# The router's product moved into the offset rows' matmul rounds, in a fused deformable convolution and expert layer

### What does this kernel compute?

```python
def _gn(v, G=32, eps=1e-5): ...            # normalize by image and group of 8 channels
def _L0_conv_ref(x, w_off, w_deform):
    offsets = _offset_conv(x, w_off)       # 3x3 convolution, 256 -> 18 channels: dy, dx of 9 taps
    return _deform_conv(x, offsets, w_deform)  # 4 corners per tap, blended, then 9 x 256 -> 256
def _L1_conv_ref(x, Wr, We, Ws, top_k):
    t = x.transpose(0, 2, 3, 1).reshape(n, c)
    probs = jax.nn.softmax(t @ Wr, axis=-1)    # router, 256 -> 4
    vals, idx = jax.lax.top_k(probs, top_k)    # top_k = 1
    ...
    return routed + shared                     # the chosen expert's product plus a shared one
x = x + _L0_conv_ref(_gn(x), ...)
x = x + _L1_conv_ref(_gn(x), ..., 1)
```

### Which lines change?

In the two steps with table and expert work, the router's two products (one for each half of the channels) join the offset rows of a patch as units 18 and 19 of the five rounds, with the router's weights beside the offset weights (`woff`), and `pick` sums 22 columns in place of 18. This is done for parts 0, 1, 2 and 4 of a strip (1, 2 and 4 in an image's first strip). The parts are moved to the slots in which the next patch's normalized pixels exist, and the addition follows in the next slot. The other patches keep their separate product. At an image's end the last output's addition is moved behind the second half of the normalization's chain, that half and what follows are moved back by one slot, the chain loses a last copy, and its sums get another place in PSUM. Constants are stored in fewer tiles.

```diff
+COLS_OUT = OFFS + EXPERTS
 PART_AT = [1, 12, 16, 21, 29]
+FOLD_PART_AT = [7, 16, 25, 29, 34]
+FOLD_ADD_AT = [8, 17, 26, 34, 35]
+FOLDED = (0, 1, 2, 4)
+LATE_PART_AT = [1, 16, 25, 29, 34]
+LATE_ADD_AT = [8, 17, 26, 34, 35]
+LATE_FOLDED = (1, 2, 4)
+FOLD_CHUNK_AT = [3, 10, 13, 19, 22, 31]
 ADD_AT = [7, 16, 17, 25, 34]
 CHUNK_AT = [3, 9, 14, 19, 24, 31]
 FIRST_PART_AT = [14, 18, 22, 26, 30]
@@ -90,6 +98,8 @@
 LOAD_SLOTS = 2
...
+MASKS_AT = [2, 4, 5]
+NORMALIZE_AT = 6
...
-        return FIRST_PART_AT, FIRST_ADD_AT, FIRST_CHUNK_AT
-    return PART_AT, ADD_AT, CHUNK_AT
+        return FIRST_PART_AT, FIRST_ADD_AT, FIRST_CHUNK_AT, ()
+    if step.expert is None:
+        return PART_AT, ADD_AT, CHUNK_AT, ()
+    if first:
+        return LATE_PART_AT, LATE_ADD_AT, FOLD_CHUNK_AT, LATE_FOLDED
+    return FOLD_PART_AT, FOLD_ADD_AT, FOLD_CHUNK_AT, FOLDED
...
-GN_A, GN_B, GN_C = 4, 4, 3
+GN_A, GN_B, GN_C = 4, 4, 2
 GN_SUMS_AT = 1
 GN_ROOT_AT = 2
-LATE_LOGITS_AT = 3
-LATE_MASKS = [4, 5, 6]
-LATE_PRODUCTS = {4: [0, 1], 5: [2, 3], 6: [4, 5], 7: [6], 8: [7]}
+LATE_NORMALIZE_AT = 3
+LATE_LOGITS_AT = 4
+LATE_MASKS = [5, 6, 7]
+LATE_PRODUCTS = {5: [0, 1], 6: [2, 3], 7: [4, 5], 8: [6, 7]}
 GN_OPS = GN_A + GN_B + GN_C
 
...
-        wrt = sb("wrt", [P, HALVES, EXPERTS])
+        wrt = woff[:, TAPS * HALVES:, OFFS:COLS_OUT]
...
-        x1_sums = p_moe[:, 0:2 * HALVES]
+        x1_sums = p_small[:, TILES * EXPERTS:TILES * EXPERTS + 2 * HALVES]
...
+            def wait_offsets(step, s):
+
+                if step.expert is None:
+                    act.wait_ge(offs_done, STRIPS * step.table + s + 1)
+                else:
+
+                    act.wait_ge(logits_done, COLS * (STRIPS * step.expert + s + 1))
+
             def gn_take_root(chain):
...
+                        if step.late_chain and first and l == LATE_NORMALIZE_AT:
                             act.wait_ge(gn_dve, GN_OPS * (chain_of[i - 1, "x1"] + 1))
-                        if step.late_chain and first and l == LATE_LOGITS_AT:
                             normalize_patch(STRIPS * step.expert, 0, False)
-                        if step.expert is not None and k == 7 and not (last and j == COLS - 1):
+                        if step.expert is not None and k == (7 if step.late_chain and first and j == 0 else NORMALIZE_AT) and not (last and j == COLS - 1):
                             normalize_patch(STRIPS * step.expert + s, j + 1, False)
...
-            def part_round(j, i, strip, bank):
-                for kh in range(QUADS * i, min(QUADS * (i + 1), TAPS * HALVES)):
+            def part_round(j, i, strip, bank, fold=False):
+                units = TAPS * HALVES + (HALVES if fold else 0)
+                for kh in range(QUADS * i, min(QUADS * (i + 1), units)):
                     k, h = divmod(kh, HALVES)
                     c = P // QUADS * (kh % QUADS)
                     row, col = k // 3, PATCH * j + k % 3 + RIM - 1
-                    mm = nc.tensor.matmul(bank[c:c + P // QUADS, 0:PIX], woff[:, kh, :],
-                                          strip[:, h, row:row + PATCH, col:col + PATCH],
-                                          start=(i == 0), stop=(kh + QUADS >= TAPS * HALVES))
+                    pixels = strip[:, h, row:row + PATCH, col:col + PATCH] if k < TAPS else xn[:, h, :]
+                    mm = nc.tensor.matmul(bank[c:c + P // QUADS, 0:PIX], woff[:, kh, :], pixels,
+                                          start=(i == 0), stop=(kh + QUADS >= units))
                 if i == PART_ROUNDS - 1:
 
                     mm.then_inc(part_done, 1)
 
-            def add_parts(g, j, parts, offs):
+            def add_parts(g, j, parts, offs, fold=False):
                 pe.wait_ge(part_copied, START + g + 1)
+                cols = COLS_OUT if fold else OFFS
                 for t in range(TILES):
-                    at = OFFS * (TILES * j + t)
-                    mm = nc.tensor.matmul(offs[:, at:at + OFFS], parts[:, P * t:P * (t + 1)], pick[:, :],
+                    at = COLS_OUT * (TILES * j + t)
+                    mm = nc.tensor.matmul(offs[:, at:at + cols], parts[:, P * t:P * (t + 1)], pick[:, 0:cols],
                                           start=True, stop=True)
-                if j == COLS - 1:
+                if fold:
+                    mm.then_inc(logits_done, 1)
+                elif j == COLS - 1:
                     mm.then_inc(offs_done, 1)
 
-            def offset_part(q, j, chunks):
+            def offset_part(q, j, l, chunks, expert_patch):
 
                 pe.wait_ge(part_copied, START + COLS * q + j)
-                pe.wait_ge(table_copied, START + CHUNKS * q + chunks)
+                pe.wait_ge(table_copied, START + CHUNKS * q + before(chunks, l))
+                if expert_patch is not None:
+                    pe.wait_ge(xn_ready, HALVES * (expert_patch + 1))
                 for i in range(PART_ROUNDS):
-                    part_round(j, i, strip, p_part)
+                    part_round(j, i, strip, p_part, expert_patch is not None)
 
             def turn_chunk(c, strip, bank):
 
@@ -745,9 +770,9 @@
                                                  rows[:, at:at + TROW], idn[:, :])
                 mm.then_inc(table_turned, 1)
 
...
+            def gn_group_sums_x1(chain):
 
                 pe.wait_ge(gn_dve, GN_OPS * chain + GN_A)
-                pe.wait_ge(out_ready, START + patches_out)
                 group_sums(x1_sums)
 
...
+                            n = beside(chunk_at, l)
+                            if n is not None:
+                                table_turn(q, n, l, part_at)
+                            n = beside(add_at, l)
+                            if n is not None:
                                 if step.expert is not None:
 
                                     g = COLS * (STRIPS * step.expert + s) + j
                                     pe.wait_ge(xm_ready, START + (EXPERTS - 1) * (g + 1))
-                                add_parts(COLS * q + beside(add_at, l), beside(add_at, l), part, p_offs)
-                            if beside(part_at, l) is not None:
-                                offset_part(q, beside(part_at, l), before(chunk_at, l))
+                                add_parts(COLS * q + n, n, part, p_offs, n in folded)
+                            n = beside(part_at, l)
+                            if n is not None:
+                                patch = COLS * (STRIPS * step.expert + s) + j + 1 if n in folded else None
+                                offset_part(q, n, l, chunk_at, patch)
                         if step.sample == 0 and first and l == LATE_SUMS:
                             gn_group_sums(chain_of[i - 1, "x"], CHUNKS * STRIPS)
                         if step.late_chain and first and j == 0:
                             late_expert_part(i, STRIPS * step.expert, l)
                         elif step.expert is not None:
...
+            def route(g, part_patch=None):
...
+                if part_patch is None:
+                    logits = p_logits.rearrange("p (t e) -> p t e", e=EXPERTS)
+                else:
+                    logits = p_offs.rearrange("p (t c) -> p t c", c=COLS_OUT)[
+                        :, TILES * part_patch:TILES * (part_patch + 1), OFFS:COLS_OUT]
...
                 gn_before(chain, stat_x1)
-                if image > 0:
-                    finish_output(STRIPS * image - 1, COLS - 1, False)
...
+            def gn_after(chain, scale, shift):
...
-                dve.wait_ge(gn_dve, base + 2)
-                if below:
-                    nc.vector.tensor_copy(shift_below[:, 0:STRIPS - 1, :],
-                                          shift[:, :].rearrange("p (o h) -> p o h", o=1)
-                                          .to_broadcast([P, STRIPS - 1, HALVES])).then_inc(gn_dve, 1)
-                else:
-                    nc.vector.tensor_copy(sq, shift[:, :]).then_inc(gn_dve, 1)
...
-                            gn_after(chain_of[i - 1, "x1"], scale_x1, shift_x1, False)
+                        if late and l == 2:
+                            gn_after(chain_of[i - 1, "x1"], scale_x1, shift_x1)
+                            if step.expert > 0:
+                                finish_output(STRIPS * step.expert - 1, COLS - 1, False)
...
+                                part_patch = None
+                                if step.table is not None and j > (1 if late else 0):
+                                    part_patch = folded[j - (2 if late else 1)]
+                                route(COLS * q + j, part_patch)
                             if late and j == 0:
                                 if k in LATE_MASKS:
                                     mask_pixels(COLS * q + j, j, 1 + LATE_MASKS.index(k), False)
-                            elif k == 2 or k == 4 or k == 6:
-                                mask_pixels(COLS * q + j, j, k // 2, False)
+                            elif k in MASKS_AT:
```

(94 more changed lines are left out.)

10 lines of the change are left out of this document (2 added, 8 removed).

### What does the profiler show before the change?

One profiled execution on the slowest core, in us unless ns is written; L12 is line 12 of the kernel. 1 busy time (PEld: TensorE's weight loads), 2 busy tenths in 40 slices (PEclk: granted clock), 3 DMA queues, 4 the chain that ended last, 5 costly groups with the idle time before them and its releaser, 6 DMA issues. The chain is left out here.

```text
span 3343.1 us, 57618 instructions
## 1 busy us (share of the span) xinstructions
PE 3176.0 (95%) x19520; PEld 2636.9 (79%) x19520; DVE 2729.6 (82%) x6951; ACT 1681.8 (50%) x3250; POOL 1807.7 (54%) x2312
## 2 busy tenths in 40 slices
PE   6798998988999999999999999999999999999999
PEld 4576776766788888878788888888878888888888
DVE  3588988879788888879888788888889989999543
ACT  3466666545455555454545455555445555555211
POOL 0366676656555555555556555555556666666100
PEclk9899999999999999999999999999999999999999
DMA  9899999999899999999999999989999999999201
GB/s 335 296 358 377 385 381 371 396 384 367 291 329 344 341 337 349 321 365 337 319 312 361 317 352 319 352 316 347 327 333 358 353 368 346 368 360 352 104 32 48
DMA packets 338739, 1087.36 MB, mean 325 GB/s; under 512 B 36816, under 2 KB 91632, under 8 KB 338192
## 3 DMA queue, kind: packets, MB, share of 16 engines
q0 software_dynamic: 259200, 943.83, 77.2%
q1 hardware_dynamic: 78160, 134.61, 11.1%
q10 hardware_dynamic: 1088, 5.24, 0.4%
HBM read 1000.23 MB, written 83.33 MB: 324 GB/s over the span
## 5 line engine op out<-in xcount | busy, mean ns | idle before, releaser
L482 POOL DMA_INDIRECT corners<-table,entry x1800 | 1695.2, 942 | 1214.2 <-PE p_turn L685 701.0
L941 DVE SCALAR_TENSOR_TENSOR p_blend<-corners,weight,p_blend 128x256 f32<-128x256 f32 x3600 | 1492.3, 482 | 365.9 <-ACT p_blend L511 360.4
L701 PE MATMUL p_acc<-val,wdef 128*128 128x256 f32 x7200 | 1718.8, 382 | 0.0
L701 PEld LDWEIGHTS p_acc<-val,wdef 128*128 128x128 f32 x7200 | 1307.6, 192 | 142.8
L520 ACT ACTIVATE val<-p_turn 128x512 f32<-128x512 f32 x900 | 536.0, 596 | 1217.8 <-PE p_turn L685 1171.3
L511 ACT ACTIVATE p_blend<-corners,small,weight 128x256 f32<-128x256 f32 x1800 | 956.9, 563 | 174.6 <-DMA corners<-table,entry 138.7
L941 DVE SCALAR_TENSOR_TENSOR corners<-corners,weight,p_blend 128x256 f32<-128x256 f32 x1800 | 778.6, 473 | 0.0
L685 PE MATMUL p_turn<-idn,corners 128*128 128x128 f32 x3600 | 575.8, 280 | 121.6 <-DVE corners L941 114.0
L685 PEld LDWEIGHTS p_turn<-idn,corners 128*128 128x128 f32 x3600 | 425.2, 144 | 271.8 <-issue 192.5
L818 PE MATMUL p_moe<-xm,wexp 128*128 128x256 f32 x1800 | 467.7, 383 | 0.0
L818 PEld LDWEIGHTS p_moe<-xm,wexp 128*128 128x128 f32 x1800 | 333.8, 190 | 53.9 <-issue 12.8
(11 more groups left out here) (106 smaller groups left out, 1393.0 us busy)
## 6 DMA issues: line engine op xcount, KB each, us to landing
table<-turned SPq DMA_DIRECT2D x180, 224.0 KB
corners<-table,entry POOLq DMA_INDIRECT x1800, 6.2
xin<-x_in_dram SPq DMA_DIRECT2D x20, 1280.0 KB, 11.1
out_dram<-x SPq DMA_DIRECT2D x20, 1280.0 KB
x<-x_in_dram SPq DMA_DIRECT2D x16, 1280.0 KB, 9.7
table<-corners SPq DMA_DIRECT2D x60, 224.0 KB, 3.6
x<-x_in_dram ACTq DMA_DIRECT2D x4, 1280.0 KB, 22.0
wdef<-w_deform_dram SPq DMA_DIRECT2D x1, 2304.0 KB, 13.0
```

Of the source, the lines that this page charges most:

```text
L482: nc.gpsimd.indirect_dma_start(corners[:, local % RING, :], None, tables[step.sample][:, :], bass.IndirectOffsetOnAxis(ap=entry[j][:, t, k ...
L701: mm = nc.tensor.matmul(p_acc[g % 2][:, PIX * m:PIX * (m + 1)], wdef[:, HALVES * k + h, P * m:P * (m + 1)], val[:, l % 2, h, :], start=(k ...
L941: nc.vector.scalar_tensor_tensor(out=corners[:, unit, 0:CH] if c == 3 else acc, in0=corners[:, unit, CH * c:CH * (c + 1)], scalar=weight[j ...
```

### How long did it take before?

| | before |
|---|---|
| time, median of 3 runs | 3345.52 us (3341.24 to 3349.19) |
| profiled execution: its time | 3344.91 us |
| profiled execution: span, granted clock | 3343.1 us, 0.988 |
| TensorE matmuls busy | 3176.0 us (95%), 19520 instructions |
| VectorE busy | 2729.6 us (82%) |
| ScalarE busy | 1681.8 us (50%) |
| GpSimd busy | 1807.7 us (54%) |
| DMA, mean rate over the span | 325 GB/s |

### Faster or slower?

The edit saved 0.93% of the run time.

The changed kernel took 3315.88 us (median of 4 runs, 3310.92 to 3317.38) where the kernel before took 3344.67 (also of 4 runs; the table ahead has three of them): 28.8 us less, a ratio of 0.9907 with a 95% interval of 0.9894 to 0.9921. The forecast was 3319 us.

The account below looks back on a forecast made before the run. The prediction took TensorE to bound the two steps: 3345.5 - 31 (removed products) + 4 (added matmuls) - 1 (images' ends) = 3317.5 us, with 2 us given back as waits 3319 us; 8 in 10 between 3309 and 3334.

Parts of the forecast that it names:

- TensorE bounds the two steps, so its work that goes is nearly all time that goes: Two steps with table and expert work: TensorE busy 738 of 750 us; removing 0.81 us on 38 patches saves 31 us.
- The added matmuls cost 0.1 us a patch, 4 us: Last, half empty round of each folded offset row: four narrow matmuls in idle column groups add 4 us in all.
- the 0.27 us: Folded offset rows: upper limit per patch for four added matmuls at 67 ns each, 10 us over all patches.
- Only 2 us come back as waits: The two steps: with less TensorE work the DMA engines get busier, but 735 stays above some 650 us; 2 us given back.
- 1 us at the images' ends: Image's end: the output's addition and a copy leave the chain, the router starts one slot later; 1 us gain over all images.
- TensorE would wait for ScalarE's copy of the sums that now follow one slot behind, 1.5 us a patch: Expert product on 38 patches: 0.6 us of slack gone if ScalarE is late by a blend; then 3376 us. Slower: 0.04.

### Why the total came out right and two of its terms did not

**TensorE bounds the two steps, so its work that goes is nearly all time that goes: the direction was right, "nearly all" was not.** The fold puts the router's products of 38 patches inside their offset rows, the runs of narrow matmuls that make the offsets. With the fold alone taken out of the changed kernel the time was 3335.0 us against 3317.0, so the fold gives 18.0 us. It is the main cause of the 28.2 to 28.8 us, and it works by removing eight matmul instructions, 0.81 us of TensorE, on each of 38 patches, 31 us in all, of which 18 became time.

**The added matmuls cost 0.1 us a patch, 4 us: too much.** An offset row with the router's products took 2.36 us and one without 2.35, so the cost is 0.01 us a patch. That the idle column groups are the reason is shown: with the same four matmuls in groups that the round already used, a row took 2.79 us and the kernel 3334.0. That is 0.43 us for the four, so the 0.27 us that the prediction called the most they could cost was too low for groups in use. The Trainium skill, "TensorE: Matmul & The Clock Gate", Part 3, says that small matmuls whose outputs lie at different 32-partition slices run at the same time in different column groups of the array. The trace agrees, with 0.01 us against 0.43.

**Only 2 us come back as waits: this step failed.** The fold was to bring 31 - 4 - 2 = 25 us and brought 18.0, and of the 31 us of work about 12 come back. The prediction looked for the give-back in the pace of the DMA engines over a whole step, and there it took the width of a window, 750 us, for the length of a step; from one image's normalization sums to the next the two steps took 802.6 and 789.4 us. The give-back came inside single slots, most of it as waits for VectorE's blend: the named waits of TensorE between 845 and 2350 us are 29.3 us with the fold and 20.0 without. The largest single place is a strip's last patch. There VectorE prepares offsets, adds up the patch before and takes its statistics in one run without a gap, and a TensorE that arrives earlier waits longer for the blend: 12.9 us over the ten strips of the two steps with the fold, 7.8 without, so 5.1 of the 12 us. With that addition and its statistics moved three slots later the wait fell to 1.2 us and the kernel to 3307.5, 9.5 us less; this is more than 5.1, as most of that wait was there without the fold too. A further 3.1 us of the 12 are in the three slots before it, and 3.2 us in the slot where the first folded row of a strip waits for the normalized pixels from ScalarE. These two were read from the traces with and without the fold, slot by slot, and not changed in a run.

**1 us at the images' ends: this step failed as well.** With the old order there and the fold kept, the kernel took 3326.5 us, so the order is worth 9.5 us. The prediction counted the operations that leave the chain (the short series of VectorE and ScalarE operations that makes an image's normalization) and gave no price to the work that waits behind them. The traces show where VectorE waits: before, it stood for 1.83 us waiting for ScalarE's square root with the next blend behind it, and TensorE waited 2.98 us for that blend; after, 0.54. The run changed the addition's place, the slot of the chain's second half and the place of its sums together, so that the exchange of blend and reciprocal is what counts is read from these traces and not isolated. The wait was in the trace before: at the second image with expert work it is the longest in the row of TensorE's waits (22.0 us, 19 times, longest 3.0), which was read only as a total, and at the first it ended at 844.17 us, just ahead of the window's start at 845.

**TensorE would wait for ScalarE's copy of the sums that now follow one slot behind, 1.5 us a patch: did not happen.** In the changed kernel no wait of TensorE for that copy is named in the two steps; the copy was done 0.66 us ahead of the product that adds the sums in most patches, and 0.14 us at the least, so the slack of 0.6 us that was read from the timeline was enough.

**The total.** Fold 18.0 and ends 9.5 make 27.5 of the 28.2 us measured on one level. The forecast had 25 and 1. It came within 3.1 us of the result by luck: the fold was taken 7 us too high and the ends 8.5 us too low, and these have nothing to do with each other. (Its own terms add up to 3319.5 us, not 3319.) The 0.7 us that remain are less than the spread of the runs; the moved slots and the fewer constants were not run alone.

### What carries over to other kernels?

Here narrow matmuls (32 weight columns) that were put into column groups which stood idle in a round cost next to nothing (0.01 us for four, against 0.43 in groups in use), but the round then has to wait for their operand, and that wait has to be priced. When work leaves the engine that sets the pace, price the give-back slot by slot at the engine next to it in order, not by its average: look for the slots in which it has no gap, and move what is not urgent out of them. And read the longest wait of a group beside its sum: where an engine that runs its instructions in order waits for a short operation elsewhere, with urgent work behind it, try exchanging the two.

### What did the runs show of the hardware?

Narrow matmuls in idle column groups ran beside those of the other groups: 36 took 2.35 us, 40 took 2.36, and 40 with the last four in groups in use 2.79.

A wait of TensorE can cost more than itself, by the clock. At the start of the second image with expert work in the kernel before, PE:

```profile
1647.32 0.74 PE L685 MATMUL p_turn<-idn,corners 128*128 128x128 f32 x4 [2.96 <-DVE corners L941]
1647.89 3.34 PE L701 MATMUL p_acc<-val,wdef 128*128 128x256 f32 x8
```

Eight matmuls took 3.34 us, and 1.89 us elsewhere. Windows of the kernel with the old order at the ends, around the same wait one image earlier (the third figure from the end is the granted clock), show the level:

```profile
840.00:844.00 4.00, 1.22 (x7) 0.77 (x5) 2.48 (x8) 1.45 (x5) 2.88 (x7) 1.00 0.58 170
844.00:846.00 2.00, 2.00 (x8) 1.59 (x9) 2.00 (x6) 1.23 (x3) 0.78 (x1) 0.67 0.56 217
846.00:848.00 2.00, 2.00 (x6) 1.41 (x6) 0.59 (x2) 1.32 (x3) 1.16 (x2) 0.50 0.49 94
```

TensorE was busy for 1.22 of 4 us, and then the granted clock stood at 0.50, the level of 1.2 GHz, for some microseconds. The kernel before had a wait of nearly the same length at that place (2.98 against 2.78 us) and kept 1.00, so the fall does not come each time. In the changed kernel the clock is 1.00 from 1628.4 to 1643.4 us, where 1640 to 1655 us was 0.89 in the kernel before; behind the third image's end it fell in both kernels (0.83 and 0.74 before, 0.78 and 0.80 after, in stretches of 4 us). So a part of what the new order at the ends gives is this clock: the eight matmuls at the first image took 3.49 us with the old order, 1.6 us more than the 1.89 elsewhere. The Trainium skill, "TensorE: Matmul & The Clock Gate", Part 1, says that activity is what holds the array at its full clock; the falls to 0.50 behind little activity agree with it, and the kernel before at its first image, which kept 1.00, shows that such a wait alone does not decide it.
